# Holding GpSimd's gathers back until two of the chunk before have landed

## The chip, the cores and the metric

The kernel runs on one core of a Trainium2 chip. The metric is the device time of the whole kernel in microseconds (us), one launch. Engines are named as in the profile: PE is TensorE (PEld its weight loads), DVE is VectorE, ACT is ScalarE, POOL is GpSimd and SP is SyncE. A gather is an indirect DMA that GpSimd issues.

## The reference

Two mixed layers follow each other on four sequences of 1024 tokens and 128 channels. Cut to what matters here:

```python
# x: (4, 1024, 128) float32
h = linear_attention(x)                # 8 heads, rotary features, a mask by heads, rms norm, gate
x1 = layernorm(x + h)
y = local_transformer(x1)              # 2 layers: windowed attention (64), gated feed-forward of width 341
x2 = layernorm(x1 + y)                 # output of the first half

# the deformable wave convolution: 33 fractional positions for each token, linear interpolation
f, p = sigmoid(waves).mean * 15 + 1, tanh(phases).mean * 16
pos = clip(token + p + (arange(33) - 16) * f, 0, 1023)
lo = floor(pos); frac = pos - lo
rows = x2[lo] * (1 - frac) + x2[lo + 1] * frac          # (token, 33, 128)
c = (rows * silu(kernel)[token, sample, head]).sum(over the 33 samples)
x3 = layernorm(x2 + silu(c @ out_w.T))

out = layernorm(x3 + top2_experts(x3))                  # 8 experts of three linear layers
```

## The kernel before, in words

The four sequences (batches b = 0 to 3) go through a pipeline. What is called `first` in the code (linear attention and the local transformer) of batch b+1 runs on the same engines, interleaved by a table of due times, with `second` (the wave convolution) of batch b. The experts (`moe`) of batches 0 to 2 are interleaved with `second` of batch 3. Every engine has its own instruction list in that order and works through it strictly in order.

The wave convolution of one batch is cut into 88 chunks (`CHUNKS`): 8 tiles of 128 tokens with 11 chunks each, and a chunk covers 3 of the 33 samples (`SC` = 3). For each sample GpSimd issues one gather: 128 partitions, one row of 256 floats each (the row of `x2` and the next one side by side), from a table in DRAM into one of 6 buffers (`GB` = 6) of the tile `gat`, which lies in `pool_c`. The row numbers are in `idx`, which DVE computes in `positions` (L1321 writes `idx`). So one batch has 264 gathers, and the whole kernel 1056.

A chunk then goes through three engines:

- GpSimd (`gather`, L730) issues the three gathers of chunk n. It first waits until chunk n-6 has been added up, because that frees the buffer (`chunk_added`; the semaphore `c_acc`).
- DVE (`second`, "g", L1236) waits until all three have landed, and multiplies the buffer by its weights in place.
- PE (`second`, "acc", L1613) adds the six 128x128 pieces of the buffer up in PSUM by matmuls against an identity, and raises `c_acc`.

All three gathers of a chunk raise one semaphore, `c_gather0` to `c_gather5` by the chunk's buffer, by 16 each; DVE waits for 48 more each time.

GpSimd is otherwise idle: its list is nothing but these gathers and their waits. Two more kinds of wait stand in it. Where `first` reaches a score or value step ("S", "O"), GpSimd waits for that step's PSUM bank (`sc_filled`, `ta_filled`); that keeps its place in the table of due times. At the first chunk of a batch it waits for `idx` (`c_pos`) and for the table in DRAM (`c_table0`). GpSimd's list runs five chunks ahead of DVE's: where DVE's list has chunk n, GpSimd's has chunk n+5.

A wait is written as `eng.wait_ge` in `reach` (L521). Where one instruction has several waits ahead of it, only one of them is carried by the instruction, and the others become wait instructions of their own on the engine's sequencer. The trace shows these as POOLq L521.

Of the kernel before, what the change touches and what calls it, by code (L numbers as in the profile page):

```python
# [43 lines left out]
SC = 3  # L44
NCH = S // SC
CHUNKS = T * NCH
BCH = TB * NCH
GB = 6
# [269 lines left out]
def build(nc, A):  # L318
    where, turns = plan(schedule("pe"))

    with ExitStack() as ctx:
# [156 lines left out]
        def lgS(m):  # L478
# [21 lines left out]
            "b_shift": 8, "b_square": 32, "b_ss": 32, "b_rn": 32, "b_sin": 16, "b_qk": 16,  # L500
            "b_max": 16, "b_recip": 16, "b_mix0": 256, "b_mix1": 256, "b_newton": 48, "c_newton": 8, "f_shift": 9, "f_edge": 1, "f_hn": 4, "f_res": 2,
            "c_silu": 2, "c_act": 4, "c_pos": 2 * POS, "c_w": T, "c_table0": 48, "c_table1": 48, "c_prod": CHUNKS, "c_acc": CHUNKS - J,
            **{f"c_gather{i}": 16 * SC * -(-(CHUNKS - i) // GB) for i in range(GB)},
            "c_z": 2, "c_bn": 16, "c_rstd": 4, "c_x3": 8, "c_saved0": 16, "c_saved1": 16,
        }

# [30 lines left out]
        def wait(eng, name, b, n):  # L537

            reach(eng, SEM[name], b * PER[name] + n)
# [158 lines left out]
        @block.gpsimd  # L698
        def _(pool):
            pool.sem_inc(setup["ready"], 1)  # L700
            nc.gpsimd.memset(x1[:, 0:1], 0.0)
            nc.gpsimd.memset(xb[:, 0:1], 0.0)
            nc.gpsimd.memset(xm[:, 0:1], 0.0)
            nc.gpsimd.memset(keyT[:], 0.0)
            nc.gpsimd.memset(none[:], 0.0)
            nc.gpsimd.memset(vmix[:], 0.0)
            nc.gpsimd.memset(vacc[:], 0.0)
            nc.gpsimd.memset(ones[:], 1.0)
            nc.gpsimd.memset(meanw[:], 1.0 / D).then_inc(setup["pool"], 1)
            pool.wait_ge(setup["pool"], 1)  # L710

            def first(b, what, *a):
                if what in ("S", "O"):
                    wait_filled(pool, (what, *a), b)

            def gather(b, n):

                if n == 0:
                    wait(pool, "c_table0", b, 48)
                if n % BCH == 0:  # L720
                    wait(pool, "c_pos", b, POS * (n // BCH) + POS_IDX)
                if n == HALF_TABLE:
                    wait(pool, "c_table1", b, 48)
                if n >= GB:
                    chunk_added(pool, b, n - GB)
                else:
                    chunk_added(pool, b - 1, CHUNKS - 1 - (CHUNKS - 1 - n) % GB)
                t, c = divmod(n, NCH)
                for s in range(SC):
                    pool.indirect_dma_start(  # L730
                        gat[:, n % GB, s, :], None, tables[b % 2],
                        bass.IndirectOffsetOnAxis(ap=idx[:, t, SC * c + s:SC * c + s + 1], axis=0),
                    ).then_inc(SEM[f"c_gather{n % GB}"], 16)

            def second(b, what, *a):
                if what == "pos" and a[0] == 0:
                    for n in range(GB - 1):
                        gather(b, n)
                elif what == "g":
                    n = a[0] + GB - 1  # L740
                    if n < CHUNKS:
                        gather(b, n)

            def moe(what, *a):
                pass

            run(pool, first, second, moe)
# [218 lines left out]
        def _(dve):  # L966
# [222 lines left out]
            def rotate(b, l, t):  # L1189
# [3 lines left out]
                if i:  # L1193
# [6 lines left out]
                V.tensor_tensor(own.rearrange("p w (h d) -> p w h d", h=HB), own.rearrange("p w (h d) -> p w h d", h=HB),  # L1200
                                ap3(rot[:, l, t, 0, 0, :], [[DH, 2], [0, HB], [1, DH]]), ALU.mult).then_inc(SEM["b_qk"], 1)

            def token_polish(at, sem, done):
                ts = slice(at, at + TB)
                V.tensor_scalar(rst[:, 0, ts], mv[:, ts, 1], LN_EPS, None, ALU.add).then_inc(sem, 1)
                done(1)
                polish(rst[:, 1, ts], rst[:, 0, ts], newt[:, 0:TB], sem, lambda k: done(1 + k))

            def second(b, what, *a):
                if what == "wk":  # L1210
                    t, = a
                    wait(dve, "c_w", b - 1, t + 1)
                    src = wait_filled(dve, ("wk", t), b)
                    V.tensor_tensor(wk[:, t, :], src[:, 0:CW], cb[:], ALU.add).then_inc(empty(("wk", t), b), 1)
                elif what == "pos":
                    positions(b, *a)
                elif what == "w":

                    t, = a
                    wait(dve, "c_pos", b, POS * (t // TB + 1))  # L1220
                    wait(dve, "c_prod", b - (t < 2), NCH * (t - 1 + (T if t < 2 else 0)))
                    for c in range(2):
                        ins = V.tensor_tensor(
                            wlh[:, t % 2, :, c, :], ap3(wk[:, t, 2 * H:], [[1, S], [S, H]]),
                            ap3(frac[:, S * t:, c], [[2, S], [0, H]]), ALU.mult)
                    ins.then_inc(SEM["c_w"], 1)
                elif what == "g":

                    n, = a
                    t, c = divmod(n, NCH)  # L1230
                    if c == 0:
                        wait(dve, "c_w", b, t + 1)
                    wait(dve, f"c_gather{n % GB}", b, 16 * SC * (n // GB + 1))
                    g4 = gat[:, n % GB].rearrange("p s (c h d) -> p (s c) h d", c=2, h=H)
                    wv = ap3(wlh[:, t % 2, SC * c, 0, :], [[H, 2 * SC], [1, H], [0, HD]])
                    V.tensor_tensor(g4, g4, wv, ALU.mult).then_inc(SEM["c_prod"], 1)  # L1236
                elif what == "co":

                    j, = a
                    wait_drained(dve, ("co", j), b)  # L1240
                    V.tensor_tensor(zc[:], zc[:], x2tok[:, TB * j:TB * (j + 1), :], ALU.add).then_inc(SEM["c_z"], 1)
                    wait(dve, "c_z", b, j + 1)
                    for t in range(TB * j, TB * (j + 1)):
                        V.bn_stats(bn[:, t, :], zc[:, t % TB, :]).then_inc(SEM["c_bn"], 1)
                    wait(dve, "c_bn", b, T * j + TB)
                    apart(dve)
                    for t in range(TB * j, TB * (j + 1)):
                        V.bn_aggr(mv[:, t, :], bn[:, t, :]).then_inc(SEM["c_bn"], 1)
                    wait(dve, "c_rstd", b, 2 * j + 2)
                    token_polish(TB * j, SEM["c_newton"], lambda k: wait(dve, "c_newton", b, 4 * j + k))  # L1250
                    wait(dve, f"c_table{j}", b, 48)
                    for t in range(TB * j, TB * (j + 1)):
                        V.tensor_scalar(x3[:, t, :], zc[:, t % TB, :], mv[:, t, 0:1], rst[:, 1, t:t + 1], ALU.subtract, ALU.mult).then_inc(SEM["c_x3"], 1)
# [45 lines left out]
            def positions(b, j):  # L1299

                ts = slice(TB * j, TB * (j + 1))
                p4, l4, f4 = pos[:, ts], lo[:, ts], frac.rearrange("p (t s) c -> p t s c", t=T)[:, ts]
                wait(dve, "c_act", b, 2 * (j + 1))
                wait(dve, "c_w", b - 1, TB * (j + 1))

                def step(i, ins):
                    ins.then_inc(SEM["c_pos"], 1)
                    wait(dve, "c_pos", b, POS * j + i)

                def spread(k):  # L1310
                    return ap3(fp[:, k, ts], [[1, TB], [0, S]])

                step(1, V.tensor_reduce(fp[:, 0:2, ts], sgt[:, 0:2, ts], AXX, ALU.add))
                step(2, V.tensor_scalar(fp[:, 2, ts], fp[:, 0, ts], 15.0 / H, 1.0, ALU.mult, ALU.add))
                step(3, V.scalar_tensor_tensor(fp[:, 3, ts], fp[:, 1, ts], 16.0 / H, base[:, ts], ALU.mult, ALU.add))
                step(4, V.tensor_tensor(p4, ap3(sidx[:], [[0, TB], [1, S]]), spread(2), ALU.mult))
                step(5, V.tensor_tensor(p4, p4, spread(3), ALU.add))
                step(6, V.tensor_scalar(p4, p4, 0.0, N - 1.0, ALU.max, ALU.min))
                step(7, V.tensor_scalar(l4, p4, 0.5, ROUND, ALU.subtract, ALU.add))
                wait(dve, f"c_gather{(BCH * (j + 1) - 1) % GB}", b - 1, 16 * SC * ((BCH * (j + 1) - 1) // GB + 1))  # L1320
                step(POS_IDX, V.tensor_scalar(idx[:, ts], l4, ROUND, 1.0, ALU.subtract, ALU.add))  # L1321
                step(9, V.scalar_tensor_tensor(f4[:, :, :, 1], l4, ROUND, p4, ALU.subtract, ALU.subtract))
                step(10, V.tensor_scalar(f4[:, :, :, 0], f4[:, :, :, 1], 1.0, None, ALU.add))
                V.tensor_scalar(f4[:, :, :, 1], f4[:, :, :, 1], -1.0, None, ALU.mult).then_inc(SEM["c_pos"], 1)  # L1324
# [520 lines left out]
```

## Time and profile before

| | |
|---|---|
| median of 3 runs | 1966.16 us (1965.78 to 1971.33) |
| the profiled execution's own time | 1960.41 us |
| span of the profile | 1958.6 us |
| PE busy | 1575.4 us, 80% of the span |
| DVE busy | 1254.2 us, 64% |
| POOL busy (1056 gathers and a few memsets) | 1116.2 us, 57% |
| ACT busy | 981.5 us, 50% |
| first and last gather issued | 335.4 and 1866.6 us after the span's start |

Times in rows are in us from the span's start unless marked ns. The busy time of a gather on POOL is that of its issue alone; the data land later. "issue" is time in which an engine waited for nothing that the profile shows.

### The profile page before, as it was taken

How to read it: one execution, taken by the hardware profiler on the slowest of the kernel's cores; microseconds unless marked ns; L12 is line 12 of the kernel's file. 1: busy time of each engine (PE TensorE's matmuls, PEld its weight loads, DVE VectorE, ACT ScalarE, POOL GpSimd, SP SyncE). 2: the span in 40 equal slices, each digit the busy share in tenths (PEclk: the TensorE clock that was granted, in tenths of full speed). 3: DMA queues.
4: the chain of work that ended last, by engine and by line, in shares of the span. 5: the costliest groups of instructions: out<-in, count | busy, mean ns of one | idle time of the engine just before them, and what ended most of it. 6: DMA issues, size and time to landing. Idle time of an engine off the chain costs nothing.

```text
span 1958.6 us, 31895 instructions
## 1 busy us (share of the span) xinstructions
PE 1575.4 (80%) x12145; PEld 1049.8 (54%) x12153; DVE 1254.2 (64%) x2158; ACT 981.5 (50%) x2363; POOL 1116.2 (57%) x1069
## 2 busy tenths in 40 slices
PE   5688787778788978778879786788798599899856
PEld 3354454446555645455546544555475367677635
DVE  6665564678777855787768657877685454354345
ACT  3266566434556664245555652456556354354324
POOL 0000001777777756677777576777775777777710
PEclk8899898989999988799999998999999799899866
DMA  4010001424333444233333342343333633333311
GB/s 160 4 26 17 17 17 43 109 89 117 115 108 101 117 92 102 77 113 115 113 102 111 87 119 86 110 116 106 105 109 89 170 113 98 105 98 105 104 23 43
DMA packets 93421, 178.73 MB, mean 91 GB/s; under 512 B 21452, under 2 KB 50264, under 8 KB 93016
## 3 DMA queue, kind: packets, MB, share of 16 engines
q0 software_dynamic: 50688, 138.48, 25.4%
q1 hardware_dynamic: 42584, 38.23, 7.1%
q8 instruction: 98, 1.61, 0.3%
q14 instruction: 51, 0.42, 0.1%
HBM read 151.46 MB, written 9.44 MB: 82 GB/s over the span
## 4 chain that ended last, share of the span: by engine, by line
PE 46%; DVE 14%; ACT 13%; POOL 13%; issue 9%; DMA 4%; SPq 1%; POOLq 0%; DVEq 0%; ACTq 0%
POOL pool_c L730 13%; PE c L1613 6%; PE pb L1509 4%; PE pa L1509 3%; DMA pool_c<-rows_of_x,idx 3%; PE sc L1588 2%; DVE pool_c L1236 2%; PE ta L1543 2%; ACT pool_a L772 2%; PE sc L1678 1%; ACT pool_a L837 1%; PE ta L1517 1%; PE pa L1551 1%; PE pa L1561 1%; PE tb L1390 1%
## 5 line engine op out<-in xcount | busy, mean ns | idle before, releaser
L730 POOL DMA_INDIRECT pool_c<-rows_of_x,idx x1056 | 1113.4, 1054 | 750.7 <-DVE pool_c L1324 381.3
L1236 DVE TENSOR_TENSOR pool_c<-pool_c 128x768 f32<-128x768 f32 x352 | 333.7, 954 | 150.7 <-DMA pool_c<-rows_of_x,idx 150.1
L1613 PE MATMUL c<-ident,pool_c 128*128 128x128 f32 x2112 | 306.3, 285 | 50.5 <-DVE pool_c L1236 50.1
L1613 PEld LDWEIGHTS c<-ident,pool_c 128*128 128x128 f32 x2112 | 251.7, 147 | 130.1 <-DVE pool_c L1236 67.2
L861 ACT ACTIVATE prob<-sc,nmax 128x128 f32<-128x128 f32 x512 | 178.8, 373 | 0.1
L1509 PE MATMUL pa<-wqkv,pool_a 128*128 128x512 f32 x192 | 109.0, 652 | 13.3 <-DVE pool_a L1186 9.6
L772 ACT COPY pool_a<-tb 128x512 f32<-128x512 f32 x188 | 113.7, 605 | 12.0 <-PE tb L1390 7.2
L1509 PE MATMUL pb<-wqkv,pool_a 128*128 128x512 f32 x192 | 107.0, 641 | 10.2 <-DVE pool_a L1186 5.6
L861 ACT ACTIVATION_READ_ACCUMULATOR prob<-sc,nmax 128x1 f32 x512 | 109.6, 214 | 0.0
L837 ACT ACTIVATE pool_a<-pb 128x512 f32<-128x512 f32 x64 | 38.2, 597 | 125.7 <-PE pb L1509 125.6
L1133 DVE TENSOR_REDUCE ssq<-pool_a 128x16 f32<-128x1024 f32 x64 | 77.8, 1216 | 35.3 <-ACT pool_a L837 35.2
L837 ACT ACTIVATE pool_a<-pa 128x512 f32<-128x512 f32 x64 | 38.2, 597 | 118.3 <-PE pa L1509 118.3
L1543 PE MATMUL ta<-vmix,pool_a 128*64 128x64 f32 x1024 | 72.0, 224 | 23.9 <-ACT pool_a L772 23.7
L1543 PEld LDWEIGHTS ta<-vmix,pool_a 128*64 128x64 f32 x1024 | 64.5, 138 | 44.3 <-issue 44.3
L1517 PE MATMUL ta<-ident,pool_a 128*128 128x128 f32 x512 | 71.5, 285 | 14.2 <-DVE pool_a L1156 14.2
L1143 DVE TENSOR_REDUCE nmax<-sc 128x8 f32<-128x1024 f32 x64 | 76.4, 1194 | 7.2 <-PE sc L1588 7.2
L1200 DVE TENSOR_TENSOR pool_a<-pool_a,rot 128x1024 f32<-128x1024 f32 x64 | 78.4, 1225 | 2.2
L1197 DVE TENSOR_TENSOR pool_a<-pool_a,rot 128x1024 f32<-128x1024 f32 x64 | 78.1, 1220 | 0.4
L941 ACT ACTIVATE prob<-prob 128x512 f32<-128x512 f32 x52 | 32.8, 631 | 81.5 <-DVE prob L1285 81.5
L1517 PEld LDWEIGHTS ta<-ident,pool_a 128*128 128x128 f32 x512 | 59.9, 146 | 25.1 <-DVE pool_a L1156 17.2
L1543 PE MATMUL ta<-vring,pool_a 128*64 128x64 f32 x1024 | 73.3, 225 | 0.0
L1588 PE MATMUL sc<-keyT,pool_a 64*64 64x128 f32 x2048 | 71.5, 278 | 0.0
(413 smaller groups left out, 3232.8 us busy)
## 6 DMA issues: line engine op xcount, KB each, us to landing
pool_c<-rows_of_x,idx POOLq DMA_INDIRECT x1056
vmix<-vring SPq DMA_DIRECT2D x128, 128.0 KB
rows_of_x<-x2tok SPq DMA_DIRECT2D x16, 256.0 KB
xtok<-in_x SPq DMA_DIRECT2D x4, 512.0 KB, 5.1
x_of_all<-x2tok SPq DMA_DIRECT2D x8, 256.0 KB, 3.0
out<-pool_c SPq DMA_DIRECT2D x8, 256.0 KB, 2.3
wqkv<-in_wqkv SPq DMA_DIRECT2D x1, 1536.0 KB
xtok<-x_of_all SPq DMA_DIRECT2D x3, 512.0 KB, 4.7
```

Of the source, the lines that this page charges most:

```text
L730: pool.indirect_dma_start(gat[:, n % GB, s, :], None, tables[b % 2], bass.IndirectOffsetOnAxis(ap=idx[:, t, SC * c + s:SC * c + s + 1], ax ...
L772: nc.scalar.copy(dst, src[:, :] if view is None else view(src)).then_inc(empty(key, b), 1)
L837: nc.scalar.activation(sq[:, w, :], src[:, :], ACT.Square).then_inc(SEM["b_square"], 1)
L861: ins = nc.scalar.activation(prob[:, n % 2, pr, e, :], sc[:, e, P * pr:P * (pr + 1)], ACT.Exp, bias=nmax[:, n % 2, e, pr:pr + 1], accum_ou ...
L1197: V.tensor_tensor(r2.rearrange("p w h (s d) -> p w h s d", s=2), bass.AP(tensor=own.tensor, offset=own.offset + 32, ap=[own.ap[0], [INNER, ...
L1200: V.tensor_tensor(own.rearrange("p w (h d) -> p w h d", h=HB), own.rearrange("p w (h d) -> p w h d", h=HB), ap3(rot[:, l, t, 0, 0, :], [[D ...
L1236: V.tensor_tensor(g4, g4, wv, ALU.mult).then_inc(SEM["c_prod"], 1)
L1509: mm(out[:, :], hT[:, P * n:P * (n + 1)], wqkv[:, l, c:c + INNER], start=True, stop=True).then_inc(full(key, b), 1)
L1517: ins = mm(out[:, P * (k % PAIRS):P * (k % PAIRS + 1)], x, ident[:], start=(k == 0), stop=(k == len(parts) - 1), is_transpose=True, skip_g ...
L1543: ins = mm(out[q, DH * (2 * pr + e):DH * (2 * pr + e + 1)], PT[:, n % 2, pr, e, q], v[:, 2 * pr + e, :], start=True, stop=True, skip_group ...
L1588: ins = mm(out[HALF * half:HALF * (half + 1), e, P * pr:P * (pr + 1)], qTs[rows, t % 2, pr, HALF * half:HALF * (half + 1)], keys, start=Fa ...
L1613: ins = mm(out[:, c:c + P], x, ident[:], start=(i == 0 and k == 0), stop=(i == BCH - 1 and k == len(parts) - 1), is_transpose=True, skip_g ...
```

## The change

GpSimd gets one more wait ahead of chunk n's three gathers: for the first two gathers of chunk n-1 (of the last chunk of the batch before, where n is 0). So that this can be told, the third gather of a chunk raises a semaphore of its own, `c_third0` to `c_third5`, and `c_gather` counts the first two only. DVE now waits for both (`landed`), in the multiply and ahead of the instruction that overwrites `idx`. No gather, matmul or vector instruction is added or removed.

```diff
-            **{f"c_gather{i}": 16 * SC * -(-(CHUNKS - i) // GB) for i in range(GB)},
+            **{f"c_gather{i}": 16 * (SC - 1) * -(-(CHUNKS - i) // GB) for i in range(GB)},
+            **{f"c_third{i}": 16 * -(-(CHUNKS - i) // GB) for i in range(GB)},
...
                     chunk_added(pool, b - 1, CHUNKS - 1 - (CHUNKS - 1 - n) % GB)
+                prev, of = (n - 1, b) if n else (CHUNKS - 1, b - 1)
+                if of >= 0:
+                    wait(pool, f"c_gather{prev % GB}", of, 16 * (SC - 1) * (prev // GB + 1))
                 t, c = divmod(n, NCH)
                 for s in range(SC):
                     pool.indirect_dma_start(
                         gat[:, n % GB, s, :], None, tables[b % 2],
                         bass.IndirectOffsetOnAxis(ap=idx[:, t, SC * c + s:SC * c + s + 1], axis=0),
-                    ).then_inc(SEM[f"c_gather{n % GB}"], 16)
+                    ).then_inc(SEM[f"c_{'third' if s == SC - 1 else 'gather'}{n % GB}"], 16)
...
+            def landed(b, n):
+                wait(dve, f"c_gather{n % GB}", b, 16 * (SC - 1) * (n // GB + 1))
+                wait(dve, f"c_third{n % GB}", b, 16 * (n // GB + 1))
+
...
-                    wait(dve, f"c_gather{n % GB}", b, 16 * SC * (n // GB + 1))
+                    landed(b, n)
...
-                wait(dve, f"c_gather{(BCH * (j + 1) - 1) % GB}", b - 1, 16 * SC * ((BCH * (j + 1) - 1) // GB + 1))
+                landed(b - 1, BCH * (j + 1) - 1)
```

On GpSimd, chunks 65 to 69 of the first batch stand like this before. A row with a bracket is the first gather of a chunk and the semaphores that are waited for ahead of it, in the order in which the engine meets them; "x2" are the chunk's other two gathers.

```order
L730 DMA pool_c<-rows_of_x_0,idx 128x256 [waits c_acc,sc_filled]
L730 DMA pool_c<-rows_of_x_0,idx 128x256 x2
L730 DMA pool_c<-rows_of_x_0,idx 128x256 [waits c_acc]
L730 DMA pool_c<-rows_of_x_0,idx 128x256 x2
L730 DMA pool_c<-rows_of_x_0,idx 128x256 [waits c_acc,ta_filled]
L730 DMA pool_c<-rows_of_x_0,idx 128x256 x2
L730 DMA pool_c<-rows_of_x_0,idx 128x256 [waits c_acc]
L730 DMA pool_c<-rows_of_x_0,idx 128x256 x2
L730 DMA pool_c<-rows_of_x_0,idx 128x256 [waits c_acc,sc_filled]
```

The same five chunks with the change:

```order
L734 DMA pool_c<-rows_of_x_0,idx 128x256 [waits c_gather4,c_acc,sc_filled]
L734 DMA pool_c<-rows_of_x_0,idx 128x256 x2
L734 DMA pool_c<-rows_of_x_0,idx 128x256 [waits c_gather5,c_acc]
L734 DMA pool_c<-rows_of_x_0,idx 128x256 x2
L734 DMA pool_c<-rows_of_x_0,idx 128x256 [waits c_gather0,c_acc,ta_filled]
L734 DMA pool_c<-rows_of_x_0,idx 128x256 x2
L734 DMA pool_c<-rows_of_x_0,idx 128x256 [waits c_gather1,c_acc]
L734 DMA pool_c<-rows_of_x_0,idx 128x256 x2
L734 DMA pool_c<-rows_of_x_0,idx 128x256 [waits c_gather2,c_acc,sc_filled]
```

Before, a chunk mostly had one semaphore, which the gather itself carried; with the change all chunks but five (chunks 1 to 5 of batch 0, which wait for `c_gather` alone) have at least two.

On DVE, the first multiplies of batch 0 (`pool_c<-pool_c`, between steps of the next batch's linear attention) before:

```order
L1236 TENSOR_TENSOR pool_c<-pool_c 128x768 [waits c_gather1]
L1020 TENSOR_TENSOR pool_a<-pool_a,csT 128x512 [waits pb_drained]
L1107 TENSOR_TENSOR lnc<-xb,pa 128x512 [waits pa_filled,f_res]
L1236 TENSOR_TENSOR pool_c<-pool_c 128x768 [waits c_gather2]
L1020 TENSOR_TENSOR pool_a<-pool_a,csT 128x512 [waits pb_drained]
```

and with the change:

```order
L1244 TENSOR_TENSOR pool_c<-pool_c 128x768 [waits c_third1,c_gather1]
L1024 TENSOR_TENSOR pool_a<-pool_a,csT 128x512 [waits pb_drained]
L1111 TENSOR_TENSOR lnc<-xb,pa 128x512 [waits pa_filled,f_res]
L1244 TENSOR_TENSOR pool_c<-pool_c 128x768 [waits c_third2,c_gather2]
L1024 TENSOR_TENSOR pool_a<-pool_a,csT 128x512 [waits pb_drained]
```

No instruction moved; each multiply has a second semaphore ahead of it.

## Rows read from the trace of the kernel before

**Rows 1.** The page: shares of the chain that ended last, by engine and line.

```profile
PE 46%; DVE 14%; ACT 13%; POOL 13%; issue 9%; DMA 4%; SPq 1%; POOLq 0%; DVEq 0%; ACTq 0%
POOL pool_c L730 13%; PE c L1613 6%; PE pb L1509 4%; PE pa L1509 3%; DMA pool_c<-rows_of_x,idx 3%; PE sc L1588 2%; DVE pool_c L1236 2%; PE ta L1543 2%; ACT pool_a L772 2%; PE sc L1678 1%; ACT pool_a L837 1%; PE ta L1517 1%; PE pa L1551 1%; PE pa L1561 1%; PE tb L1390 1%
```

**Rows 2.** The page: costliest groups (busy us, mean ns | idle before, releaser).

```profile
L730 POOL DMA_INDIRECT pool_c<-rows_of_x,idx x1056 | 1113.4, 1054 | 750.7 <-DVE pool_c L1324 381.3
L1236 DVE TENSOR_TENSOR pool_c<-pool_c 128x768 f32<-128x768 f32 x352 | 333.7, 954 | 150.7 <-DMA pool_c<-rows_of_x,idx 150.1
```

**Rows 3.** The view of waits: waiter <- releaser, us in total, times, longest.

```profile
DVE pool_c L1236 <- DMA pool_c<-rows_of_x,idx: 150.1, 94, 6.0
...
POOL pool_c L730 <- PE c L1613: 69.6, 68, 9.1
```

**Rows 4.** The chain in order of time, one chunk: start, us, what.

```profile
491.93 0.02 POOLq L521
...
493.35 0.95 POOL pool_c L730
494.29 0.30 issue
494.60 2.77 DMA pool_c<-rows_of_x,idx
497.37 0.02 issue
497.39 0.96 DVE pool_c L1236
```

**Rows 5.** Timeline of POOL: first gather of first and last chunk, each batch.

```profile
335.44 1.09 POOL L730 DMA_INDIRECT pool_c<-rows_of_x,idx  x1 [332.01 <-DVE pool_c L1324]
...
703.18 0.95 POOL L730 DMA_INDIRECT pool_c<-rows_of_x,idx  x1 [0.31 <-issue]
...
723.05 0.94 POOL L730 DMA_INDIRECT pool_c<-rows_of_x,idx  x1 [16.42 <-DVE pool_c L1324]
...
1102.71 0.94 POOL L730 DMA_INDIRECT pool_c<-rows_of_x,idx  x1 [0.30 <-issue]
...
1122.63 0.94 POOL L730 DMA_INDIRECT pool_c<-rows_of_x,idx  x1 [16.48 <-DVE pool_c L1324]
...
1496.70 0.95 POOL L730 DMA_INDIRECT pool_c<-rows_of_x,idx  x1 [0.30 <-issue]
...
1516.55 0.94 POOL L730 DMA_INDIRECT pool_c<-rows_of_x,idx  x1 [16.40 <-DVE pool_c L1324]
...
1864.05 0.95 POOL L730 DMA_INDIRECT pool_c<-rows_of_x,idx  x1 [0.30 <-issue]
```

**Rows 6.** The chain: landings of gathers, ends of two clusters (10 and 8 pieces).

```profile
1697.80 2.66 DMA pool_c<-rows_of_x,idx
...
865.11 2.85 DMA pool_c<-rows_of_x,idx
...
457.02 3.89 DMA pool_c<-rows_of_x,idx
...
1551.81 6.05 DMA pool_c<-rows_of_x,idx
```

**Rows 7.** Timeline, PE and POOL: a late `c_acc`, chunk 68 of batch 0.

```profile
622.57 0.82 PE L1613 MATMUL c<-ident,pool_c 128*128 128x128 f32 x6
...
623.66 1.13 POOL L730 DMA_INDIRECT pool_c<-rows_of_x,idx  x1 [1.11 <-PE c L1613]
```

**Rows 8.** The same views, a late `c_acc` ahead of chunk 65 of batch 0.

```profile
608.69 0.82 PE L1613 MATMUL c<-ident,pool_c 128*128 128x128 f32 x6
...
610.26 0.94 POOL L730 DMA_INDIRECT pool_c<-rows_of_x,idx  x1 [2.71 <-PE c L1613]
```

**Rows 9.** Windows: first batch of gathers, and after the last gather (PEclk: granted clock).

```profile
335.00:723.00 388.00, 321.20 (x2692) 213.37 (x2692) 279.79 (x456) 204.74 (x520) 284.03 (x264) 0.94 0.38 105
...
1867.00:1958.00 91.00, 57.39 (x251) 41.08 (x251) 49.63 (x192) 34.51 (x72) 0.49 (x1) 0.67 0.13 30
```

## The prediction

> **What bounds the kernel now.** I read the shares of the chain that ended last first [rows 1]. PE holds 46% of it, but in many small pieces; the largest single entry is GpSimd's gather line L730 with 13%, and the landing of those gathers adds 3 to 4%. GpSimd's busy share of 57% does not show this, because a gather leaves 0.30 us of "issue" behind it [rows 4]: 1056 gathers at a mean of 1054 ns [rows 2] plus 0.30 are 1430 us, and the gathers run from 335 to 1867 us [rows 5], which is 1532 us. The reader should see that GpSimd has about 100 us to spare in the whole stretch. Part of it are the three turns from one batch to the next, about 16.4 us each [rows 5], where GpSimd waits for `idx`; another part are 69.6 us in which all six buffers were full and it waited for PE's additions [rows 3]. In the other direction DVE's multiplies waited 94 times, 150.1 us in all, for a gather to land [rows 3]. So GpSimd is close to being the bound, and what the change adds to its time for one chunk is soon the time of the kernel.
>
> **One chunk on GpSimd now.** From the first gather of chunk 0 to that of chunk 87 the four batches take 367.7, 379.7, 374.1 and 347.5 us (differences of neighbouring starts in [rows 5]), together 1469.0 us for 348 steps, or 4.22 us a chunk. Three gathers back to back are 3 x (1.054 + 0.30) = 4.06 us; the difference is mostly the full buffers.
>
> **One chunk with the change.** The next chunk starts when the second gather of this one has landed. The step is a sum of three terms.
>
> Term 1, from the first issue to the second: 1.054 + 0.30 = 1.35 us [rows 2, 4]; undisturbed it is 0.95 + 0.30 = 1.25.
>
> Term 2, from the second issue to its landing. The trace gives landings on the chain alone: 2.77 us from the start of the issue in the chunk shown [rows 4]. There are 18 such pieces; 10 lie between 2.66 and 2.85 us (mean 2.76), 8 between 3.89 and 6.05 (mean 4.87) [rows 6]. These were waited for, which favours late ones: 94 of 352 chunks waited at all [rows 3], and 8 of 18 of those on the chain were late, so about 0.27 x 0.44 = 0.12 of all. That makes 2.76 + 0.12 x 2.11 = 3.0 us, which I take. The ends are 2.76 (none late) and 2.76 + 0.27 x 2.11 = 3.33 (late in every chunk that waited).
>
> Already terms 1 and 2 give 4.35 us, more than the 4.06 that three issues need. So the third gather does not cover the wait: GpSimd stands still once in each chunk.
>
> Term 3, from the release to the next issue. The trace has no wait of GpSimd for a gather, but it has late releases by PE. Where the gather itself carries the only wait, it starts 0.27 us after the matmuls' end: 622.57 + 0.82 = 623.39, start 623.66 [rows 7]. Where two semaphores stand ahead of it, it starts 0.75 us after: 608.69 + 0.82 = 609.51, start 610.26 [rows 8]. Chunk 68 has one semaphore in the order shown with the change, chunk 65 two, and the late one, `c_acc`, is met first there, in a wait instruction of its own (POOLq L521, as in [rows 4]); the gather behind it is taken up only after that. With the change `c_gather` is met first in nearly every chunk. The row it is nearest to is chunk 65's: 0.75 us. The other end is 0.27.
>
> The step is 1.35 + 3.0 + 0.75 = 5.10 us. 348 x 5.10 = 1774.8 us, less 1469.0 is 305.8. The five chunks whose gather carries `c_gather` itself save 5 x 0.48 = 2.4. **The sum is +303 us.**
>
> **What else the change touches.** The full-buffer wait (69.6 us) goes, since GpSimd is now the last to come; it is inside the 4.22 us that the new step replaces, so nothing is subtracted twice. The turns between batches stay: there GpSimd waits for `idx`, which DVE's list has behind the last multiplies, and both move along. The stretches before 335 us and after the last gather have no gather in them. DVE's second semaphore costs between 0 and 0.48 us a multiply (the difference of [rows 7, 8], as the nearest price). Behind it stand the next batch's steps on DVE, and PE's addition; but GpSimd's next issue hangs on landings, not on DVE, as long as a buffer is free, so I take 0 on the path. The cover is gone only at a batch's last chunk: up to 4 x 0.48 = 2 us. The work of `first` and `moe` beside the gathers fits: PE is busy 321 us in a batch of 388 [rows 9], and a batch will be 87 x 5.10 + 20 = 464 us. SP's list is the same; its transfers meet the same gathers, more thinly spread.
>
> **A rule weighed against the rows.** The slowest step of the sum is the landing. The fastest of the 18 pieces took 2.66 us from the start of its issue [rows 6], though POOL's issue had ended 1.7 us earlier. The Trainium skill, "DMA: Bandwidth & Descriptors", section "Anatomy of one DMA — SWDGE (gpsimd) path", gives a fixed 2.0 us plus bytes over 436 GB/s, which for 128 KiB is an estimate of 2.3 us. By that the step would be 1.35 + 2.3 + 0.75 = 4.40 us and the kernel 2023 us. The trace disagrees, with 2.66 as its lowest, and the sum stays with the rows.
>
> **Against its own time.** The profiled execution took 1960.4 us; with +303 it takes 2264. The median of the runs lies 5.8 us above it, so the changed kernel should come between 2264 and 2270; I say 2267.
>
> **Rivals.**
> - *The restart is cheap.* If GpSimd starts 0.27 us after the landing in every chunk, the step is 4.62 us: 348 x 4.62 - 1469 = +139, or 2102 us. For it: [rows 7], and the short wait. Against it: [rows 8] with the order of the names. Chance 0.10.
> - *No change: the lead absorbs it.* GpSimd may lose 69.6 us on full buffers [rows 3] before anyone waits, 0.2 us a chunk; so a step up to 4.26 us costs nothing, and the time stays at 1966. It needs landing plus restart within 4.26 - 1.35 = 2.9 us. The lowest rows, 2.66 + 0.27, just miss it, and the buffers are full at some places only. The skill's 2.3 us would bring it there with a restart of 0.27. Chance 0.03.
> - *Faster: late landings go.* If the 8 late pieces on the chain come from gathers queued behind each other, fewer in flight would bring them from 4.87 to 2.76 us: 8 x 2.1 = 17 us off, 1949 us. It decides only where the second landing and the restart fit into the third issue, 2.7 us after the second issue began. Against it: the fast pieces too were landings with a stream of gathers about them [rows 4]. Chance 0.03.
> - *Slower still: PE's clock.* PE would be busy 321 of 464 us, 69%, against 83% in the first batch, at a granted clock of 0.94 [rows 9]. After the last gather, with PE 63% busy, 0.67 was granted [rows 9]. At 0.67 PE's 321 us would be 450, just inside a batch; the turns between batches (3 x 20 us) would be about 21 us longer, and places where PE falls behind would add as much again: 2267 + 40 = 2307 us. Chance 0.14.
>
> **How the numbers follow.** My forecast has the remaining 0.70. Its own range goes by the landing and is 2215 to 2325 us: the hard ends, 2.76 and 3.33 us, give 2183 and 2382, but each needs all chunks alike. With the slower rival the range that leaves out 2 in 10 is 2180 to 2345 us; the cheap restart lies below it. About 0.3% (6 us) is what this measurement can tell from no change. Faster by more has 0.03 (its rival), within it 0.03 (the lead), slower 0.94 (forecast, cheap restart, clock).
>
> **What would show it.** In the changed profile: (1) the first gather of a chunk idles about 1 us, released by a landing, some 345 times, and the full-buffer waits by PE nearly vanish; (2) the step from chunk to chunk is about 5.1 us, 4.75 where nothing disturbs it; (3) POOL's busy time stays near 1113 us; (4) DVE waits for gathers far more often than 94 times; (5) the stretch before the first gather and that after the last keep their lengths. The prediction is wrong if the gather starts 0.3 us after the landing it waits for, if landings are faster when fewer gathers are in flight, or if the step is 4.3 us or less.

## The result and the profile after

The changed kernel takes 2293.1 us (median of 9 runs, 2280.52 to 2313.52); the kernel before took 1969.94 us in the runs beside it (10 runs, 1965.78 to 1972.32). The ratio is 1.1647, with a 95% interval of 1.1611 to 1.1683: slower by 323 us, where 303 had been forecast. The profiled execution took 2296.87 us with a span of 2295.1 us, which is 336.5 us more than the span before.

The page of the changed kernel: the busy times, then the chain that ended last by engine and by line, then the two groups that answer to [rows 2] (busy us, mean ns of one | idle before, releaser):

```profile
PE 1690.8 (74%) x12145; PEld 1114.0 (49%) x12153; DVE 1258.1 (55%) x2158; ACT 978.5 (43%) x2363; POOL 1098.9 (48%) x1069
...
DMA 33%; PE 24%; issue 13%; POOL 12%; DVE 9%; ACT 8%; SPq 1%; POOLq 0%; DVEq 0%; ACTq 0%
DMA pool_c<-rows_of_x,idx 32%; POOL pool_c L734 12%; PE c L1621 3%; PE pa L1517 2%; PE pb L1517 2%; PE sc L1596 1%; DVE pool_c L1244 1%; ACT pool_a L776 1%; PE ta L1551 1%; SPq L685 1%; PE pa L1569 1%; PE pb L1569 1%; PE pb L1578 1%; PE tb L1398 1%; PE pb L1510 1%
...
L734 POOL DMA_INDIRECT pool_c<-rows_of_x,idx x1056 | 1096.1, 1038 | 1105.2 <-DMA pool_c<-rows_of_x,idx 446.2
L1244 DVE TENSOR_TENSOR pool_c<-pool_c 128x768 f32<-128x768 f32 x352 | 336.1, 957 | 595.5 <-DMA pool_c<-rows_of_x,idx 595.1
```

The landing of gathers was 3% of the chain by line [rows 1] and is 32% now, while PE fell from 46% to 24%. GpSimd's own work did not grow: its gathers are busy 1096.1 us after 1113.4 [rows 2]. Its idle time did, by 1105.2 - 750.7 = 354.5 us. The two together are +337.2 us, the growth of the span to within 1 us.

The waits of the changed kernel (waiter <- releaser, us in total, times, longest):

```profile
DVE pool_c L1244 <- DMA pool_c<-rows_of_x,idx: 595.1, 229, 6.0
POOL pool_c L734 <- DMA pool_c<-rows_of_x,idx: 446.2, 300, 4.3
POOL pool_c L734 <- DVE pool_c L1332: 380.2, 4, 331.7
...
POOL pool_c L734 <- PE c L1621: 46.4, 37, 2.5
```

The second row had no counterpart before. The multiplies' waits for a landing grew from 150.1 to 595.1 us [rows 3]: DVE now waits for what GpSimd sends late. The last row still names PE's additions as the releaser, as [rows 3] did. That name is not the cause: chunk by chunk, the addition that had to free the buffer was over at least 4.1 us before the gather started (the end of the sixth matmul of chunk n-6 against the start of chunk n), while before it ended 0.27 or 0.75 us ahead of 21 chunks that GpSimd started late. A releaser is inferred from semaphore events, and `c_acc` counts the additions of all chunks, so that a later chunk's addition can raise it close to the landing.

One chunk on the chain (start, us, what):

```profile
934.29 0.94 POOL pool_c L734
935.23 0.30 issue
935.54 2.83 DMA pool_c<-rows_of_x,idx
938.37 0.02 issue
938.39 0.02 POOLq L522
938.41 0.70 issue
939.11 0.94 POOL pool_c L734
```

and the same chunk in GpSimd's timeline (start, us of the issue, [idle before <- releaser]):

```profile
934.29 0.94 POOL L734 DMA_INDIRECT pool_c<-rows_of_x,idx  x1 [1.35 <-DMA pool_c<-rows_of_x,idx]
935.54 1.04 POOL L734 DMA_INDIRECT pool_c<-rows_of_x,idx  x1 [0.30 <-issue]
936.88 0.95 POOL L734 DMA_INDIRECT pool_c<-rows_of_x,idx  x1 [0.30 <-issue]
939.11 0.94 POOL L734 DMA_INDIRECT pool_c<-rows_of_x,idx  x1 [1.28 <-DMA pool_c<-rows_of_x,idx]
...
335.17 1.09 POOL L734 DMA_INDIRECT pool_c<-rows_of_x,idx  x1 [331.74 <-DVE pool_c L1332]
...
783.01 0.94 POOL L734 DMA_INDIRECT pool_c<-rows_of_x,idx  x1 [2.12 <-DMA pool_c<-rows_of_x,idx]
...
803.73 0.94 POOL L734 DMA_INDIRECT pool_c<-rows_of_x,idx  x1 [16.96 <-DVE pool_c L1332]
...
1255.76 0.95 POOL L734 DMA_INDIRECT pool_c<-rows_of_x,idx  x1 [2.04 <-DMA pool_c<-rows_of_x,idx]
...
1275.45 0.94 POOL L734 DMA_INDIRECT pool_c<-rows_of_x,idx  x1 [15.71 <-DVE pool_c L1332]
...
1736.59 0.95 POOL L734 DMA_INDIRECT pool_c<-rows_of_x,idx  x1 [2.09 <-DMA pool_c<-rows_of_x,idx]
...
1756.38 1.42 POOL L734 DMA_INDIRECT pool_c<-rows_of_x,idx  x1 [15.75 <-DVE pool_c L1332]
...
2201.25 0.94 POOL L734 DMA_INDIRECT pool_c<-rows_of_x,idx  x1 [2.33 <-DMA pool_c<-rows_of_x,idx]
```

The reader sees the three terms in a row. The second gather starts 1.25 us after the first, it lands 2.83 us after that, and the next chunk starts 0.74 us after the landing (939.11 - 938.37). The sum is 4.82 us. The third gather's issue ends at 937.83, so GpSimd then stands still for 1.28 us. The later rows are the first gathers of chunk 0 and of chunk 87 in each batch, as in [rows 5]. From chunk 0 to chunk 87 the differences are 447.8, 452.0, 461.1 and 444.9 us, together 1805.9 us for 348 steps, or 5.19 us a chunk after 4.22. The steps grew by 336.9 us, which again is the growth of the span. The turns between batches take 20.7, 19.7 and 19.8 us (19.9, 19.9 and 19.9 before), and from the last of these rows to the end of the span it is 93.8 us after 94.6 before.

The windows of the first batch and of the end (us, then each engine's busy time, granted clock, DMA share, GB/s):

```profile
335.00:786.00 451.00, 337.54 (x2658) 224.69 (x2659) 272.17 (x432) 197.60 (x510) 273.56 (x264) 0.89 0.31 88
2203.00:2295.00 92.00, 57.14 (x251) 40.34 (x250) 48.58 (x191) 34.54 (x72) 1.48 (x2) 0.67 0.12 30
```

PE is busy 337.5 of 451 us, 75%. Its mean granted clock is 0.89 of full speed after 0.94 [rows 9], so it lay at the lower of its two levels, 1.2 against 2.4 GHz, for somewhat more of the batch.

### The profile page after: what moved, and what is told of

Read it like the earlier page. It is cut to its first block, busy times and chain, and to the rows that moved or that the text cites. A ratio compares the mean times of both kernels' runs of the same rounds, so it can differ in the third digit from the quotient of the medians.

```text
span 2295.1 us, 32463 instructions
## 1 busy us (share of the span) xinstructions
PE 1690.8 (74%) x12145; PEld 1114.0 (49%) x12153; DVE 1258.1 (55%) x2158; ACT 978.5 (43%) x2363; POOL 1098.9 (48%) x1069
## 4 chain that ended last, share of the span: by engine, by line
DMA 33%; PE 24%; issue 13%; POOL 12%; DVE 9%; ACT 8%; SPq 1%; POOLq 0%; DVEq 0%; ACTq 0%
DMA pool_c<-rows_of_x,idx 32%; POOL pool_c L734 12%; PE c L1621 3%; PE pa L1517 2%; PE pb L1517 2%; PE sc L1596 1%; DVE pool_c L1244 1%; ACT pool_a L776 1%; PE ta L1551 1%; SPq L685 1%; PE pa L1569 1%; PE pb L1569 1%; PE pb L1578 1%; PE tb L1398 1%; PE pb L1510 1%
## 5 line engine op out<-in xcount | busy, mean ns | idle before, releaser
L734 POOL DMA_INDIRECT pool_c<-rows_of_x,idx x1056 | 1096.1, 1038 | 1105.2 <-DMA pool_c<-rows_of_x,idx 446.2
L1244 DVE TENSOR_TENSOR pool_c<-pool_c 128x768 f32<-128x768 f32 x352 | 336.1, 957 | 595.5 <-DMA pool_c<-rows_of_x,idx 595.1
L1621 PE MATMUL c<-ident,pool_c 128*128 128x128 f32 x2112 | 334.8, 303 | 176.2 <-DVE pool_c L1244 175.7
L1621 PEld LDWEIGHTS c<-ident,pool_c 128*128 128x128 f32 x2112 | 272.4, 156 | 268.3 <-DVE pool_c L1244 211.6
L1517 PE MATMUL pa<-wqkv,pool_a 128*128 128x512 f32 x192 | 118.2, 701 | 13.1 <-DVE pool_a L1190 8.8
L1517 PE MATMUL pb<-wqkv,pool_a 128*128 128x512 f32 x192 | 117.2, 696 | 9.8 <-DVE pool_a L1190 5.0
L1525 PE MATMUL ta<-ident,pool_a 128*128 128x128 f32 x512 | 78.6, 303 | 44.0 <-DVE pool_a L1160 44.0
L1525 PEld LDWEIGHTS ta<-ident,pool_a 128*128 128x128 f32 x512 | 65.3, 156 | 57.6 <-DVE pool_a L1160 50.0
L1525 PE MATMUL tb<-ident,pool_a 128*128 128x128 f32 x512 | 75.5, 296 | 0.0
```

Source lines behind the costliest of these rows:

```text
L734: pool.indirect_dma_start(gat[:, n % GB, s, :], None, tables[b % 2], bass.IndirectOffsetOnAxis(ap=idx[:, t, SC * c + s:SC * c + s + 1], ax ...
L1517: mm(out[:, :], hT[:, P * n:P * (n + 1)], wqkv[:, l, c:c + INNER], start=True, stop=True).then_inc(full(key, b), 1)
L1525: ins = mm(out[:, P * (k % PAIRS):P * (k % PAIRS + 1)], x, ident[:], start=(k == 0), stop=(k == len(parts) - 1), is_transpose=True, skip_g ...
L1621: ins = mm(out[:, c:c + P], x, ident[:], start=(i == 0 and k == 0), stop=(i == BCH - 1 and k == len(parts) - 1), is_transpose=True, skip_g ...
```

## The experiments

All ratios are to the kernel before, measured on the same chip.

**Only the split of the semaphore.** GpSimd's new wait is taken away, and DVE still waits for two semaphores.

```diff
-                prev, of = (n - 1, b) if n else (CHUNKS - 1, b - 1)
-                if of >= 0:
-                    wait(pool, f"c_gather{prev % GB}", of, 16 * (SC - 1) * (prev // GB + 1))
```

> The changed kernel without GpSimd's new wait: only the third gather's own semaphore and DVE's second wait are left. Theory (a step on GpSimd is first issue to second issue + landing + restart, and DVE's second semaphore is off the path): the time of before, 1970 us, within 0.5%. Rival (the second semaphore ahead of DVE's multiply costs on the path, up to 0.48 us a chunk): up to 1970 + 352 x 0.48 = 2139 us.

Measured: 1962.97 us, ratio 0.9959 (0.9939 to 0.9978). The split costs nothing; the whole loss is GpSimd's wait. The 0.4% that it seems to give is not a lasting gain, as the pair of runs at the end of this section shows.

**Waiting for two chunks back.** The same wait, one chunk looser.

```diff
-                prev, of = (n - 1, b) if n else (CHUNKS - 1, b - 1)
+                prev, of = (n - 2, b) if n > 1 else (CHUNKS - 2 + n, b - 1)
```

> The new wait stays, in the same place and form, but for chunk n-2 instead of n-1. Theory: that chunk's second gather has landed about 4.5 us after its first issue, which is 0.4 us after the first issue of chunk n-1, so the wait and the restart of 0.74 us both lie under the issues of chunk n-1 (4.06 us); 1970 to 1985 us. Rival (a second semaphore ahead of each chunk costs its 0.48 us on GpSimd whether it is late or not): a step of 4.06 + 0.48 = 4.54 instead of 4.22 us, 1970 + 348 x 0.32 = 2081 us.

Measured: 1968.44 us, ratio 0.9978 (0.9955 to 1.0002). The wait instruction stands ahead of nearly every chunk as in the changed kernel, and costs nothing. So it is not the presence of the instruction that costs, but that its semaphore comes late. The waits of this kernel:

```profile
POOL pool_c L734 <- PE c L1621: 38.3, 42, 9.1
POOL pool_c L734 <- DMA pool_c<-rows_of_x,idx: 20.0, 36, 4.5
```

Most of the 36 waits put down to a landing are the ordinary gap of 0.30 us. GpSimd stood still for 0.35 us or more ahead of 23 of the 348 chunks. By the trace's landing events, the times at which a gather's last data raised its semaphore, only three of these started 0.74 us behind a landing; the other 20 started 0.27 or 0.74 us behind the addition that freed the buffer, as in the kernel before. With two chunks back the landing and the restart end under the issues of the chunk between, and with one chunk back they cannot.

**The late wait on the gather itself.** The wait for chunk n's first two gathers is written behind the issue of chunk n instead of ahead of chunk n+1's other waits. It holds back the same gathers, but now `c_acc` goes into the wait instruction, and the gather carries `c_gather`.

```diff
-                prev, of = (n - 1, b) if n else (CHUNKS - 1, b - 1)
-                if of >= 0:
-                    wait(pool, f"c_gather{prev % GB}", of, 16 * (SC - 1) * (prev // GB + 1))
...
                     ).then_inc(SEM[f"c_{'third' if s == SC - 1 else 'gather'}{n % GB}"], 16)
+                if b < B - 1 or n < CHUNKS - 1:
+                    wait(pool, f"c_gather{n % GB}", b, 16 * (SC - 1) * (n // GB + 1))
```

> The same wait for the same two gathers, but written right behind the issue of a chunk instead of ahead of the next, so that it comes first among the waits and the next gather carries it itself; c_acc goes into the wait instruction. Theory: the restart falls from 0.74 to 0.27 us in every step that ends with a landing, some 343: 2293 - 343 x 0.48 = 2128 us, a step of about 4.7 us. Rival (the restart is not a term of its own; GpSimd simply cannot start before the landing is through): as the changed kernel, 2293 us.

Measured: 2163.32 us, ratio 1.0994 (1.0948 to 1.104). Two places of its chain, one without and one with a wait instruction shown:

```profile
1232.89 2.71 DMA pool_c<-rows_of_x,idx
1235.60 0.26 issue
1235.86 1.09 POOL pool_c L731
...
902.40 0.02 POOLq L522
902.42 0.21 issue
902.63 0.94 POOL pool_c L731
```

The gather starts 0.26 us after the landing instead of 0.74. Over the trace's landing events it is 0.26 in all 324 chunks in which GpSimd stood still. The same gathers are held back for the same landings; what differs is where the wait stands in the list, and with it which of the two semaphores the gather carries. On that hang some 130 us (2293.1 - 2163.3) of the changed kernel's loss. By the traces the steps sum to 1666.7 us, 4.79 a chunk, which is 0.40 less than with the change and not 0.48. By the landing events, the second landing takes 3.21 us in the mean here and 3.11 with the change, counted from the start of the issue as everywhere in this document. That 0.1 a chunk, 35 us in all, is the miss against the 2128 us expected. It is the gather's own issue, which is busy 1.20 us in the mean here and 1.09 with the change; from the end of the issue on both take 2.02. Why the second issue is longer when chunks follow more closely stays open.

**Waiting for the first gather alone.** `c_gather` counts the first gather only, `c_third` the other two; GpSimd waits for `c_gather` as in the change. The counts that are waited for change with it, which the cut leaves out.

```diff
-                    ).then_inc(SEM[f"c_{'third' if s == SC - 1 else 'gather'}{n % GB}"], 16)
+                    ).then_inc(SEM[f"c_{'third' if s else 'gather'}{n % GB}"], 16)
```

> GpSimd waits for the first gather of chunk n-1 only (c_gather counts one, c_third two); form and place of the wait as in the change. Theory: landing 3.1 us after the first issue, restart 0.74, together 3.85 us, less than the 4.06 us of three issues, so the mean step is hidden; late landings (about one in eight, 4.9 us) still cost about 0.2 us a chunk on average: 1970 to 2040 us. Rival (every wait for a landing empties GpSimd's sequencer and costs a restart of 0.74 us on top of the issues): 1970 + 352 x 0.74 = 2230 us.

Measured: 2005.0 us, ratio 1.0143 (1.0093 to 1.0194). The first gather's landing takes 3.07 us in the mean (2.78 in the median), and with a restart of 0.74 that ends before three issues do (4.06 us). So the wait is covered, except where a landing is late. GpSimd stood still for 0.35 us or more ahead of 86 chunks: ahead of 68 for a landing, and ahead of 18 for an addition, as in the kernel before. The step is 4.35 us.

**Waiting for all three.** The change with one more wait, for chunk n-1's third gather.

```diff
                     wait(pool, f"c_gather{prev % GB}", of, 16 * (SC - 1) * (prev // GB + 1))
+                    wait(pool, f"c_third{prev % GB}", of, 16 * (prev // GB + 1))
```

> The change with one wait more: GpSimd waits for all three gathers of chunk n-1, so that none is in flight while it issues. Theory (step = issues up to the last gather waited for + its landing + restart of 0.74): one more issue of 1.3 us in the step, 5.19 + 1.32 = 6.5 us, 348 x 1.32 = +459, 2752 us. Rival (landings are late because gathers are in flight together): the landing falls from 3.1 towards 2.8 us, a step of 6.2 us, 2645 us.

Measured: 2708.67 us, ratio 1.3767 (1.3714 to 1.3821), between the two expectations. GpSimd's timeline:

```profile
934.37 0.95 POOL L735 DMA_INDIRECT pool_c<-rows_of_x,idx  x1 [0.30 <-issue]
937.99 1.09 POOL L735 DMA_INDIRECT pool_c<-rows_of_x,idx  x1 [2.67 <-PE c L1622]
```

From the third issue to the next chunk it is 3.62 us here. Less a restart of 0.74 that leaves 2.88 for the landing, with no other gather behind it. Over the whole trace the landing events give a mean of 2.87 (and 0.77 for the restart), against 3.11 in the changed kernel. About half of the difference is the gather's own issue, 0.96 us here against 1.09, and the other half lies behind it, 1.91 against 2.02. So a landing was shorter here, where gathers are further apart, but by some two tenths only; most of it stays. The second row names PE's addition as its releaser; in this run the addition that frees the buffer was over at least 12 us before each chunk's first gather, so here too the name is wrong.

**Other rows of the table.** In the changed kernel the positions are left out of the row numbers: every sample of a token gathers the token's own row, so that no row is asked for by more than one partition of a gather.

```diff
-                step(POS_IDX, V.tensor_scalar(idx[:, ts], l4, ROUND, 1.0, ALU.subtract, ALU.add))
+                step(POS_IDX, V.tensor_scalar(idx[:, ts], ap3(base[:, ts], [[1, TB], [0, S]]), 0.0, None, ALU.add))
```

> The changed kernel, with row numbers that leave out the positions: every gather fetches the token's own row, so that no row is fetched twice by one gather (128 neighbouring rows). The convolution it computes is another one; its work and its time otherwise the same. Theory: the landings at a batch's ends, where positions are clamped to the first or last token (about 8 of 88 chunks, late by 0.4 to 1.4 us), become 2.8 us, some 6 us a batch; the other late ones come from elsewhere and stay: 2293 - 25 = 2268 us. First rival (all late landings come from the rows): 3.11 becomes 2.76 us in every chunk, 348 x 0.35, 2171 us. Second rival (rows don't matter): 2293 us.

Measured: 2258.78 us, ratio 1.1489 (1.1446 to 1.1533), 34 us less than the changed kernel, near the 2268 us of the theory. The steps sum to 1768.0 us, 5.08 a chunk. The difference is largest at the ends of a batch, where by the reference's `clip` the real positions are cut off at the first or last token and many partitions ask for the same row. The landing of the very last gather of each batch shows it, on the chains of three kernels. Before:

```profile
705.68 4.94 DMA pool_c<-rows_of_x,idx
1105.21 4.99 DMA pool_c<-rows_of_x,idx
```

With the change:

```profile
785.82 4.09 DMA pool_c<-rows_of_x,idx
1258.79 4.09 DMA pool_c<-rows_of_x,idx
```

With each token's own row:

```profile
781.47 3.07 DMA pool_c<-rows_of_x,idx
1246.29 2.67 DMA pool_c<-rows_of_x,idx
```

The other two batches give 4.91 and 5.05, 3.84 and 4.40, 2.71 and 2.72 us. A token's own rows are neighbours in the table as well; that distinct rows alone do it is not shown, though away from a batch's ends the landing changed by 0.08 us only.

**Without GpSimd's other waits.** The kernel before, and that with the split semaphore alone, each without the waits for `sc_filled` and `ta_filled` that keep GpSimd in its place.

```diff
-                if what in ("S", "O"):
-                    wait_filled(pool, (what, *a), b)
+                pass
```

> The kernel before without GpSimd's waits for the score and value steps of the first half. 98 chunks lose their second semaphore, so no restart of 0.74 is left beside those at a batch's first chunk, and GpSimd may run ahead as far as the buffers go. Theory: those restarts were late in some ten chunks only, 10 x 0.48 = 5 us off at most: 1965 to 1972 us. Rival (GpSimd loses 0.48 us at each of the 98): 47 us off, 1923 us.

> The same with the third gather's own semaphore, without the change's wait. e1_split_only came out 0.4% faster than the kernel before, which the theory has no term for. Theory: the split changes nothing, e8_split_no_pacing and e6_no_pacing agree within 0.3%. Rival (the split itself gains): 0.4% below e6_no_pacing.

Measured: 1971.81 us, ratio 1.001 (0.9992 to 1.0029), and with the split 1969.58 us, ratio 1.0004 (0.9985 to 1.0023). Neither the waits nor the split matter to the time. Without the waits all 22 late chunks start 0.27 us behind the addition, where in the kernel before 14 did and seven took 0.75; that is some 3 us in all, near the theory's 5. The 0.4% of the first experiment does not come back, and no version beat the kernel before by more than that.

## Why the prediction was right

**The bound.** GpSimd had about 0.16 us a chunk to spare (4.22 less 4.06). The growth of its step from 4.22 to 5.19 us became the time of the kernel: steps +336.9 us, span +336.5. One reading ahead of the sum was too large: of the 68 waits with 69.6 us [rows 3], 47 are the ordinary gap of 0.30 us. All six buffers were full ahead of 21 chunks, and GpSimd lost 49 us by it. The sum doesn't use that figure.

**Term 1, the first issue to the second: 1.35 us forecast.** 1.33 from start to start, over the 348 steps. Right.

**Term 3, the restart: 0.75 us forecast.** 0.74, as [rows 8] had it. This was the step on which the forecast and its nearest rival parted, and the experiment with the late wait on the gather decides it: the same hold, with the late semaphore on the gather, restarts in 0.26, as [rows 7] had it. The reason given, that the gather behind a wait instruction is taken up only after it, fits both runs, and the 21 late additions of the kernel before (14 at 0.27 us, where the gather carries `c_acc`, and seven at 0.75, where a wait instruction does), but is argued: the trace has no row for what GpSimd's sequencer does in the 0.70 us of issue.

**Term 2, the landing: 3.0 us forecast.** This is the term that was mis-sized: 5.19 - 1.33 - 0.74 = 3.12, and 3.11 by the landing events. The steps came to 1805.9 us where 1774.8 - 2.4 = 1772.4 had been forecast; the 33.5 us between are this term, less some 7 us that the first term gave back. A landing counted from the start of the issue has the issue in it, and that part was taken too short. The ten ordinary landings on the chain, 2.76 us, had issues of 0.96 us in the mean, while the second issue takes 1.09 in the mean with the change. The first term was given the mean issue (1.054), the second one that is nearly undisturbed. What lies behind the issue was sized well: 1.81 us in the median, and 0.21 more in the mean for late landings, where 0.25 had been forecast (from 3.0 less 2.76).

The run with own rows puts a size on late landings of one kind, rows that many partitions share: 1805.9 - 1768.0 = 37.9 us, or 0.11 a chunk. By the landing events, the first and last four chunks of a batch fell from 3.70 to 3.04 us by it, the others from 3.07 to 2.99. That is a part of the late landings; where the others come from stays open. The second gather lands 1.81 us behind the end of its issue, in the median of all chunks, with the split alone, with the change and with the late wait on the gather: holding GpSimd back did not make the ordinary landing faster.

**The cost of nothing for the rest** held. Turns and ends kept their lengths, and DVE's second semaphore costs nothing (first and last experiment).

**What would show it.** (1) GpSimd stands still ahead of all 348 chunks behind the first of a batch, for 1.45 us in the mean and 1.28 in the chunk shown; the full-buffer waits are gone, although the list still puts 46.4 us down to PE. (2) The step is 5.19 us, and 4.82 in the chunk shown; 5.1, and 4.75 undisturbed, were forecast. (3) POOL's gathers are busy 1096. (4) DVE waited 229 times. (5) The ends stayed. Of the signs of being wrong, faster landings with fewer gathers in flight came in part: at a batch's ends, but not in the ordinary chunk.

**The rivals.** *The cheap restart* is real, but not in this order of waits; with it the kernel takes 2163, not 2102, since the landing stays long. *The lead absorbs it* fell: what it asks for is nearly what the runs with a looser wait have, for the first gather alone (+1.4%) and two chunks back (no change). With 49 us of full buffers in place of 69.6, its bound was 4.20 us instead of 4.26. *Late landings go* was half true as a mechanism: the last landing of a batch fell from 4.94 to 4.09 us with fewer gathers in flight, but it could not pay for 1 us in every chunk. *PE's clock* did fall, 0.94 to 0.89 in the first batch, but PE's part of the chain fell as well, no turn grew by more than 0.9 us, and the end did not grow. The estimate of 2.3 us for a landing by the Trainium skill ("DMA: Bandwidth & Descriptors", section "Anatomy of one DMA — SWDGE (gpsimd) path") is not reached in the changed kernel either: the chunk shown has 2.83, and the shortest of its second gathers took 2.60 by the landing events.

## What to carry to other kernels

A wait between one round of an engine's DMAs and the next costs landing plus restart, less the issues from the waited-for one to the end of the round, which run in that time anyway: here 3.11 + 0.74 - 2 x 1.35 = 1.15 us over the 4.06 us of three issues. Work that sum out, and wait for the round before the last one instead if the buffers allow: here that cost nothing. Where an instruction must wait for two semaphores, let the DMA carry the one that comes late and put the early one into the wait instruction: here that took 0.48 us off each restart and 0.40 off each round. An engine with a low busy share may still be the bound when each of its instructions leaves a fixed gap behind it.

## What the runs showed that was not expected

- The last gather of a batch, many of whose partitions ask for the same row, lands late: after 4.9 to 5.1 us before, 3.8 to 4.4 with the change, and 2.7 to 3.1 when every partition has its own row. So here the time of a gather depended on its row numbers, and on the gathers around it.
- In the run with the late wait on the gather, the wait instruction, which by the program waits for a semaphore raised long before, is still recorded at the landing (902.40), just ahead of the gather. So a wait instruction's place in the trace doesn't tell which of the two semaphores was late.
